# Scaled triangles of the first two decay matmuls: eight ScalarE copies in place of two GpSimd products

### Which function is being tuned?

```python
def segsum(a):
    cs = jnp.cumsum(a, axis=-1)
    ss = cs[..., :, None] - cs[..., None, :]
    mask = jnp.tril(jnp.ones((T, T), dtype=bool))
    return jnp.where(mask, ss, -jnp.inf)

def ssd(x, A, B, C, chunk):            # 4 heads of 64 channels, state of 128
    L = jnp.exp(segsum(A))
    Y_diag = jnp.einsum('bcln,bcsn,bhcls,bcshp->bclhp', C, B, L, x)
    ...
dt = jax.nn.softplus(dt + dt_bias)     # [tokens, 4 heads]
A = -jnp.exp(A_log)
y = ssd(xh * dt[..., None], A * dt, Bm, Cm, CHUNK)

x = x + 0.5 * ffn(layernorm(x))        # 8 experts, top 2
x = x + mamba_and_mlp(layernorm(x))
x = x + 0.5 * ffn(layernorm(x))
```

### What does the change do?

The products of tiles 0 and 1 of every quad leave GpSimd's list. ScalarE makes them with four activations each, one per head, `Copy` with a per-row scale taken from `DA`. They stand in ScalarE's list ahead of the last two `conv_silu` calls of the step. GpSimd keeps the products of tiles 2 and 3, and waits before each for the semaphore count of the ones before.

```diff
@@ GpSimd, decay(k, u, i)
                 hold(m_da, k + 1)
                 hold(m_r, QT * k + i - 1)
+                hold(m_sl, QT * k + i)
                 pool.tensor_tensor(SLH[i % 2], rep(TRI, HEADS), bc(DA[u][:, 4 * i:4 * i + 4], P), ALU.mult
                                    ).then_inc(m_sl, 1)
@@ GpSimd, step
                 if ahead:
                     softplus_b(k + 1, v)
-                    decay(k + 1, v, 0)
-                    decay(k + 1, v, 1)
                     decay(k + 1, v, 2)
@@ ScalarE
+            def decay(k, u, i):
+
+                act.wait_ge(m_da, k + 1)
+                wait(act, m_r, QT * k + i - 1)
+                wait(act, m_sl, QT * k + i)
+                for h in range(HEADS):
+                    last = act.activation(SLH[i % 2][:, h, :], TRI, ACT.Copy, scale=DA[u][:, 4 * i + h:4 * i + h + 1])
+                last.then_inc(m_sl, 1)
@@ ScalarE, step
                 if ahead:
+                    decay(n, v, 0)
+                    decay(n, v, 1)
                     conv_silu(n, v, 2)
                     conv_silu(n, v, 3)
```

### What did one profiled run look like?

One profiled execution on the slowest core, in us unless ns is written; L12 is line 12 of the kernel. 1 busy time (PEld: TensorE's weight loads), 2 busy tenths in 40 slices (PEclk: granted clock), 3 DMA queues, 4 the chain that ended last, 5 costly groups with the idle time before them and its releaser, 6 DMA issues.

```text
span 1526.5 us, 32388 instructions
## 1 busy us (share of the span) xinstructions
PE 1295.9 (85%) x8731; PEld 1090.7 (71%) x8732; DVE 1009.4 (66%) x3154; ACT 829.0 (54%) x2099; POOL 774.1 (51%) x1169
## 2 busy tenths in 40 slices
PE   4479999999568799997899999997776999999960
PEld 3379999999245566665576667765544999999960
DVE  6834564777477688888978787887546445547552
ACT  4346666666345555664556666654433676666630
POOL 0777277075545554444344444434437742771766
PEclk9999999999788899999999999998889999999985
DMA  9634344243000000000000000000201333442452
GB/s 348 243 98 115 88 123 121 73 125 103 25 14 15 15 15 1 1 1 1 1 1 2 1 1 1 2 1 1 81 20 56 108 101 89 123 120 81 122 166 72
DMA packets 119306, 102.03 MB, mean 67 GB/s; under 512 B 13568, under 2 KB 107776, under 8 KB 118656
## 3 DMA queue, kind: packets, MB, share of 16 engines
q1 hardware_dynamic: 102784, 66.82, 14.4%
q0 software_dynamic: 16384, 33.59, 7.3%
HBM read 49.50 MB, written 50.86 MB: 66 GB/s over the span
## 4 chain that ended last, share of the span: by engine, by line
PE 62%; DVE 15%; POOL 9%; issue 7%; ACT 4%; DMA 1%; DVEq 1%; POOLq 0%; ACTq 0%; SPq 0%
PE bank L1014 15%; PE bank L1039 14%; POOL arena L450 5%; PE bank L1147 4%; PE bank L1242 3%; PE bank L1108 3%; PE bank L1236 3%; POOL xs L438 3%; PE bank L1179 2%; PE bank L1232 2%; PE bank L998 2%; DVE arena L1704 2%; PE bank L1116 2%; PE bank L1210 1%; ACT arena L597 1%
## 5 line engine op out<-in xcount | busy, mean ns | idle before, releaser
L450 POOL DMA_INDIRECT arena<-ys,pos x256 | 245.5, 959 | 232.0 <-DMA ys<-arena 150.6
L438 POOL DMA_INDIRECT xs<-arena,pos x256 | 246.9, 965 | 139.2 <-issue 77.2
L1014 PE MATMUL bank<-arena 128*128 128x128 f32 x2432 | 300.2, 277 | 2.1 <-ACT arena L643 2.1
L1039 PE MATMUL bank<-W,arena 128*128 x2432 | 296.7, 275 | 1.0 <-DVE arena L1564 1.0
L1014 PEld LDWEIGHTS bank<-arena 128*128 128x128 f32 x2432 | 286.9, 194 | 3.6 <-ACT arena L643 3.5
L1039 PEld LDWEIGHTS bank<-W,arena 128*128 128x128 f32 x2432 | 283.6, 192 | 1.3 <-issue 1.3
L1564 DVE TENSOR_SCALAR arena<-bank,arena 128x128 f32<-128x128 f32 x608 | 171.2, 345 | 164.8 <-PE bank L1014 124.1
L652 ACT ACTIVATE arena<-W 128x516 f32 x304 | 177.1, 641 | 61.7 <-ACT arena L658 38.4
L658 ACT ACTIVATE arena<-bank,arena 128x128 f32<-128x128 f32 x608 | 172.5, 374 | 2.5 <-PE bank L1014 2.5
L643 ACT ACTIVATE arena<-bank 128x256 f32<-128x256 f32 (+1 forms) x152 | 62.0, 408 | 175.6 <-PE bank L998 144.0
L1583 DVE TENSOR_TENSOR arena<-bank,B 128x128 f32<-128x128 f32 x304 | 73.9, 285 | 69.0 <-PE bank L1039 66.5
(11 more groups left out here) (257 smaller groups left out, 2418.0 us busy)
## 6 DMA issues: line engine op xcount, KB each, us to landing
arena<-xs SPq DMA_DIRECT2D x152, 128.0 KB
ys<-arena SPq DMA_DIRECT2D x152, 128.0 KB
W<-w2p SPq DMA_DIRECT2D x2, 2048.0 KB, 12.3
xs<-arena SPq DMA_DIRECT2D x1, 4096.0 KB, 28.2
xs<-arena,pos POOLq DMA_INDIRECT x256, 2.4
arena<-ys,pos POOLq DMA_INDIRECT x256, 2.5
out<-X SPq DMA_DIRECT2D x8, 512.0 KB, 5.3
xs<-arena SPq DMA_DIRECT2D x1, 3072.0 KB, 35.7
```

Source lines behind the costliest of these rows:

```text
L438: pool.indirect_dma_start(out=xs[c], out_offset=bass.IndirectOffsetOnAxis(ap=pos[g][:, w, t:t + 1], axis=0), in_=xn_tile(c, t), in_offset= ...
L450: pool.indirect_dma_start(out=rows[:, w, :], out_offset=None, in_=ys[c], in_offset=bass.IndirectOffsetOnAxis(ap=pos[c % GROUPS][:, w, t:t ...
L1014: last = pe.matmul(psHid[par][a][:, h * P:(h + 1) * P], w1c[2 * r + a][:, h * P:(h + 1) * P], xT[par][:, a * P:(a + 1) * P], start=True, s ...
L1039: last = pe.matmul(psOut[par][:, a * P:(a + 1) * P], Hh[par][:, h, a * P:(a + 1) * P], W2[:, ds(e[a], 1), h, :], start=(h == 0), stop=(h = ...
```

### How long did it take before?

| what | value |
|---|---|
| time before, median of 3 runs | 1529.63 us (1528.90 to 1529.87) |
| time of the profiled execution | 1528.35 us |
| its span | 1526.5 us, mean granted clock 0.942 |
| TensorE busy | 1295.9 us (85%) |
| VectorE busy | 1009.4 us (66%) |
| ScalarE busy | 829.0 us (54%) |
| GpSimd busy | 774.1 us (51%) |
| decay products on GpSimd (line 534) | 64, 69.0 us, from 414.4 to 1046.6 us |
| decay matmuls (line 1147) | 128, from 415.5 to 1048.8 us |

### What was predicted before the run?

The prediction took the Mamba layer's waits to run mostly through TensorE; four steps at 1.1 us, seven at 0.4 to 0.5 and 2 us at the start (4.4 + 3.2 + 2) added about 10 us: 1540 us, range 1531 to 1549.

### Faster or slower?

The edit saved 0.58% of the run time.

| what | before | after |
|---|---|---|
| time, median of 4 runs each | 1529.75 us (1528.90 to 1531.35) | 1520.89 us (1520.09 to 1522.66) |
| ratio after to before | | 0.9942, 95% interval 0.9925 to 0.9960 |
| span of the profiled execution | 1526.5 us | 1519.5 us |
| VectorE busy | 1009.4 us | 987.8 us |
| ScalarE busy | 829.0 us | 866.9 us |

The kernel became 8.9 us faster. VectorE, whose list of instructions is untouched, lost 21.6 us of busy time. That is the first thing to ask about: an engine can only be busy for less time on the same instructions if single instructions got shorter.

The account below looks back on a forecast made before the run.

Parts of the forecast that it names:

- GpSimd has slack there: Mamba layer: GpSimd's two products of 1.04 us lie on the chain of waits only at the layer's very start.
- The sum of the prediction: Mamba layer: TensorE stalls of 4.4 + 3.2 + 2, about 10 us slower in all.
- the copies' cost: ScalarE, ahead of the last two convolution outputs: eight copies at 0.3 us, 2.4 us, delaying TensorE's first decay matmul.
- the first preparation: Start of the Mamba layer: copies and two convolution outputs follow the softplus with nothing to hide them, about 2 us.
- the early ones: Early Mamba steps, with VectorE's convolution on the chain: ScalarE idles 7.50 us before the same outputs, hiding the copies.
- The other side: Mamba layer: 0.2 us copies hidden by slack, later triangles and Newton roots sooner, 1526 us; chance of over 0.2% faster 0.05.

### Why was the prediction wrong?

The forecast was 1540 us, 10 us slower; the kernel took 1520.89 us against 1529.75 us before, 8.9 us faster.

**The step that failed: "GpSimd has slack there, so the two products of 1.04 us that the change takes from it lie on the chain only at the very start of the layer."** Nothing waited for the products, that is true. But they cost without being waited for: an instruction of VectorE's layer norm, with its inputs in SBUF, that starts while a 128 x 512 product of 1.04 us runs on GpSimd ends only when the product does. The sum of the prediction put this at nothing. In step 7 of the Mamba layer (around 755 us), where VectorE also does a layer norm, four VectorE instructions of 0.2 us took 0.92 to 1.06 us, each beside one product; with two of the products gone and the other two later, they took 0.17 to 0.19 us. In sum VectorE's busy time fell from 1009.4 to 987.8 us with the same instructions. With two products a step added again to the changed kernel, their result read by nobody, the time was 1535.37 us, 14.5 us up; with GpSimd taken up about as long by five short 128 x 16 operations in their place it was 1521.16 us. So the main cause of the measured gain is that two of GpSimd's four long products a step no longer hold VectorE, in the steps where TensorE waits for VectorE. Their presence was worth 13.3 us (left out of the kernel before with nothing in their place, 1517.50 against 1530.80 us) to 14.5 us, the clock's part, below, included.

The Trainium skill, "SBUF — State Buffer", section "SBUF: two separate sides", states this as an exclusive lock: of a VectorE instruction with two SBUF inputs, or in a 2-port mode, and a GpSimd instruction, whichever comes first has the shared port pair to its end. The trace agrees, with the durations above. VectorE instructions with one of two inputs in PSUM kept their durations beside a product (0.69 us for 128 x 512, 0.42 us for 128 x 256), which fits the same sentence, since they have only one input in SBUF. The 0.2 us operations do not show the lock: VectorE instructions that overlapped one were longer by less than 0.01 us on average.

**What stands of the forecast: the copies' cost, where TensorE sets the pace.** I said that eight copies take 2.4 us and that the first decay matmul then stalls 1.1 us in the steps without the router's matmuls, 0.4 us in those with, and 2 us in the first preparation. Measured: 2.67 us for the eight; 1.4 us a step in steps 4 to 6, which have no router matmuls; 0 us in step 8 and 0.7 us in each of steps 9 to 12, which have them; 2.7 us at the start (TensorE's wait there grew from 11.05 to 13.79 us). With the products of steps -1, 4, 5 and 8 to 12 given back to GpSimd, and the copies left in the other eight, the kernel took 1512.59 us, 8.3 us less than with copies in all; my sum for the whole change was 10.

**In the steps of VectorE the same stall costs nothing**, and this I had seen only for the early ones. In step 7 the first decay matmul starts at 750.39 us in the kernel with copies in VectorE's steps only, and at 748.50 us in the kernel with neither copies nor the two products; yet the first matmul that waits for VectorE's work starts at 756.77 and 756.83 us. A page that says "TensorE 62% of the chain" for the kernel hid three steps (6, 7 and 14) in which VectorE's chain decides; I had read one ordinary step and one with the router's matmuls, and none of these three.

**The clock added to the gain.** In step 7 the wait of TensorE for VectorE shrank from 4.48 to 1.32 us, and the mean granted clock from 760 to 770 us rose from 0.66 to 1.00, that is from partly 1.2 GHz to 2.4 GHz throughout. By the starts of the same matmuls, 3.1 us of that step's gain are the shorter wait and 2.6 us the clock behind it; step 14 shows the same, 2.9 and 2.7 us by the start of the down projection. No run changed the clock alone, so this split is read from the traces. The copies themselves had a part in it. With neither copies nor products TensorE waited once in step 14, for 3.52 us, and the granted clock fell to 1.2 GHz behind the wait; with the copies in VectorE's steps it waited 1.49 and 1.84 us, and the clock stayed at 2.4 GHz. By this and one more stretch at 1.2 GHz, which the second kernel does not have, the first fell 3.0 us behind in the traces (medians 1517.50 and 1512.59 us).

**The other side** that I named (copies of 0.2 us, a freed GpSimd that serves the later triangles and the Newton roots sooner, 1526 us) came out on the measured side but not by that way: the copies of a tile came every 0.3 us, and with GpSimd taken up by short operations about as long as by the two products the gain stayed (1521.16 us).

### What carries over to other kernels?

- Work on GpSimd that nobody waits for is not free. Before pricing a move off GpSimd (or onto it), compare single VectorE instructions of one line beside a GpSimd instruction and away from it; a 0.2 us instruction that sometimes takes 1 us shows the cost.
- Price a change per kind of step, not in the average one: the same edit cost 8.3 us in the eight steps that TensorE set and brought all of its gain in the eight that VectorE set. Made only there it gave 18.2 us (1530.80 to 1512.59), made everywhere 8.9 (1529.75 to 1520.89).
- To tell a held resource from a full queue, put the same occupation back in another form: here one kernel with two long products a step and one with five short operations were 14.2 us apart (1535.37 and 1521.16).

### What did the runs show of the hardware?

- A VectorE instruction that is held is shown as busy, not idle: in the layer norm, instructions of 0.17 to 0.20 us read 0.82 to 1.06 us, with no idle time that names GpSimd. A shorter busy time with the same instruction count is how it comes to light (1009.4 to 987.8 us with 3,154 instructions).
- Small GpSimd operations did not hold VectorE: with five 128 x 16 multiplies in place of two products of 128 x 512, spread over 1.84 us, the VectorE instructions beside them took 0.18 to 0.20 us, also where they overlapped a multiply of 0.21 us. Whether the length of the single instruction, its elements or the pauses make the difference is not shown; a long product cut into pieces was not run.
- ScalarE's eight 128 x 128 copies from SBUF ran while VectorE did its norm, and neither became longer: 2.67 us for the eight, as in the other steps, and 0.17 to 0.20 us a norm instruction in step 7 of the changed kernel.
- The granted clock fell behind the longer waits of TensorE: its mean was 0.66 in a 10 us stretch in which a wait of 4.48 us ended, 0.79 where one of 3.52 us ended, 1.00 where one of 1.32 us ended. The length of the wait alone did not decide it: in step 7 the mean was 0.83 where a wait of 2.71 us ended, with the two products added again to the changed kernel, and 1.00 where one of 2.98 us ended, with the products left out and no copies.
